# Mixture-of-experts stages: the gate applied to each expert's down product on the token side

**Profiler page.** How to read it: one execution, slowest core, us unless ns; L and a number is a source line. 1 busy time by engine, 2 the same in 40 slices (tenths; PEclk the granted TensorE clock), 3 DMA queues, 4 the chain that set the end, 5 groups by cost and what they waited for, 6 DMA issues and landing times.

```text
span 279.0 us, 4682 instructions; the slowest of 8 cores (274.8 to 279.0 us)
## 1 busy us (share of the span) xinstructions
PE 232.8 (83%) x1719; PEld 162.8 (58%) x1719; DVE 171.2 (61%) x511; ACT 155.6 (56%) x284; POOL 45.5 (16%) x63
## 2 busy tenths in 40 slices
PE   7789999958787989999994888858697898778865
PEld 2478599943344569999962454534344595345455
DVE  2737766997991673655556981285833344794493
ACT  3756797913586757779225365253467561556450
POOL 7000234760330004458200000000000000000000
PEclk9975999998999999999997799995999599999999
DMA  6999219981012000940000000000000000000000
GB/s 132 321 335 307 102 32 295 311 332 53 17 58 78 0 2 27 345 168 13 0 2 0 0 0 2 0 3 17 2 0 17 25 0 2 1 0 2 1 0 21
DMA packets 7104, 21.09 MB, mean 76 GB/s; under 512 B 1188, under 2 KB 3620, under 8 KB 6440
## 3 DMA queue, kind: packets, MB, share of 16 engines
q1 hardware_dynamic: 7080, 20.78, 23.4%
HBM read 19.99 MB, written 0.13 MB: 72 GB/s over the span
## 4 chain that ended last, share of the span: by engine, by line
PE 54%; DVE 28%; ACT 8%; issue 5%; DMA 2%; SPq 1%; DVEq 0%; ACTq 0%
PE ps L553 11%; PE ps L818 10%; DVE small L1378 8%; PE ps L1197 4%; PE ps L1237 4%; PE ps L1223 3%; PE ps L597 3%; PE ps L105 2%; PE ps L1172 2%; PE ps L793 2%; DMA consts<-in_consts 2%; ACT P L1337 1%; PE ps L1005 1%; PE ps L117 1%; PE ps L1246 1%
## 5 line engine op out<-in xcount | busy, mean ns | idle before, releaser
L1378 DVE TENSOR_REDUCE small<-ps 128x2 f32<-128x512 f32 x64 | 41.4, 687 | 5.2 <-PE ps L1197 5.0
L1337 ACT ACTIVATE P<-ps 128x1024 f32<-128x1024 f32 x32 | 31.4, 1021 | 22.1 <-PE ps L1223 22.0
L553 PE MATMUL ps<-x_hi,w_hi 128*128 128x256 f16 x129 | 35.8, 277 | 1.8 <-DVE P L892 1.3
L1197 PE MATMUL ps<-KZ,Qs 128*128 128x256 f16 x128 | 24.9, 295 | 13.7 <-DVE small L1378 8.2
L177 POOL TENSOR_TENSOR w_lo<-ring,w_hi 128x256 f16<-128x256 f32 (+2 forms) x25 | 28.1, 1140 | 48.6 <-ACT ring L168 38.6
L553 PE MATMUL ps<-x_lo,w_hi 128*128 128x256 f16 x129 | 35.9, 278 | 0.0
L553 PE MATMUL ps<-x_hi,w_lo 128*128 128x256 f16 x129 | 35.9, 278 | 0.0
L105 PE MATMUL ps<-NM 128*128 128x512 f16 x106 | 30.5, 421 | 4.8 <-DVE small L683 2.9
L818 PE MATMUL ps<-w_down,PH 128*128 128x128 f32 x224 | 30.2, 281 | 0.7 <-DVE PH L912 0.6
L818 PEld LDWEIGHTS ps<-w_down,PH 128*128 128x128 f32 x224 | 27.8, 195 | 1.8 <-DVE PH L912 1.2
L892 DVE SCALAR_TENSOR_TENSOR P<-ps,PL 128x512 f32<-128x512 f32 (+1 forms) x23 | 15.5, 679 | 17.5 <-PE ps L553 14.4
(11 more groups left out here) (279 smaller groups left out, 393.4 us busy)
## 6 DMA issues: line engine op xcount, KB each, us to landing
ring<-in_l1f_up SPq DMA_DIRECT2D x9, 512.0 KB, 5.8
w_down<-in_l1f_dn SPq DMA_DIRECT2D x1, 2304.0 KB, 19.2
ring<-in_l0f_up SPq DMA_DIRECT2D x4, 512.0 KB, 9.6
w_down<-in_l0f_dn SPq DMA_DIRECT2D x1, 2048.0 KB, 20.5
l0f_aux<-in_l0f_aux SPq DMA_DIRECT2D x1, 1108.0 KB, 14.0
gating<-in_gating SPq DMA_DIRECT2D x1, 1056.0 KB, 10.8
w_down<-in_l2f_dn SPq DMA_DIRECT2D x1, 1024.0 KB, 8.0
ring<-in_l2f_up SPq DMA_DIRECT2D x2, 512.0 KB, 6.7
```

Of the source, the lines that this page charges most:

```text
L553: ins = nc.tensor.matmul(out, w[:, at:at + P], x[:, :], start=(n == 0), stop=(n == 2))
L1197: ins = nc.tensor.matmul(k.ps[:, j % 2, t * N:(t + 1) * N], k.Qs[:, g, t * P:(t + 1) * P], k.KZ[:, self.group_keys(g), j, :], start=True, ...
L1337: nc.scalar.activation(k.P32[:, u % 4, :], s, ACT.Exp, scale=self.scale).then_inc(self.s_ex, 1)
L1378: nc.vector.tensor_reduce(self.mx[:, g % 2, :, j], k.ps[:, j % 2, :].rearrange("p (t n) -> p t n", t=T), X_AXIS, ALU.max).then_inc(self.s_ ...
```

**Timings so far.**

- median of 3 runs: 281.42 us (280.78 to 282.69)
- profiled execution: 280.75 us; span of its slowest core 279.0 us
- busy in the span: PE 232.8 us (83%), DVE 171.2 (61%), ACT 155.6 (56%), POOL 45.5 (16%)
- layer 1 experts, 93.80 to 141.80 us: PE busy 46.42, DVE 26.73, ACT 30.79, POOL 18.28; PEclk 1.00
- layer 2 experts, 213.80 to 234.30 us: PE busy 19.34, DVE 9.83, ACT 11.10; PEclk 0.83
- layer 3 experts, 264.30 to 279.00 us: PE busy 9.41, DVE 9.14, ACT 4.42; PEclk 1.00
- L892, 128x512: x18 in layer 1, mean 691 ns
- L948, 128x128 from PSUM: x2 in layer 1, mean 347 ns

**Reference program.**

```python
# layer 1: 32 experts + 4 shared blocks, hidden 128, top 4
h = silu(einsum('nd,ehd->neh', flat, gate_w)) * einsum('nd,ehd->neh', flat, up_w)
out = (sel * topk_scores[:, :, None]).sum(axis=1)       # sel = picked rows of h @ down_w
out = out + silu(flat @ sgate_w.T) * (flat @ sup_w.T) @ sdown_w.T
# layer 2: 8 experts, hidden 256, top 2
h1 = gelu(einsum('bsd,edf->ebsf', mla_out, w1) + b1[:, None, None, :])
h2 = einsum('ebsf,efd->ebsd', h1, w2) + b2[:, None, None, :]
y = hs + 0.3 * einsum('bse,ebsd->bsd', combine, h2)
# layer 3: 8 experts + 1 shared, hidden 128, top 2
hidden = square(relu(einsum('nd,ehd->neh', xf, w1)))
out = einsum('ned,ne->nd', hidden @ w2, we) + shared
# every layer
x = x + tanh(g_ffn[l]) * out
```

**Modification.** The one-hot products, the constant that holds them and its load, the turned fp16 gates and their split in two parts are gone. The down product of each gated expert has a PSUM place of its own (two 512-column banks in turn, one for a unit), with the tokens on the partitions, where the gate is one number for a partition. VectorE adds it to `x` by `scalar_tensor_tensor`, once for each token tile and expert. The layer's `tanh` is folded into the gates. Downs run 2 units behind ups everywhere; layer 1 has three PSUM places for ups. In layer 2 the output bias has a place of its own and is added ahead of the last units. In the attentions the turning of the third group comes after the last weighing.

```diff
-        for name, dst in (("gating", k.gating), ("l2m", k.w["l2m"]), ("l3x", k.w["l3x"]), ("l1f_dn", k.dn["l1f"])):
+        for name, dst in (("l2m", k.w["l2m"]), ("l3x", k.w["l3x"]), ("l1f_dn", k.dn["l1f"])):
...
+        nc.vector.tensor_copy(k.identh[:, :], k.ident).then_inc(k.s_identh, 1)
...
+        nc.vector.tensor_scalar(k.tanh_mix[:, :], k.tanh_g[:, 5:6], 0.3, None, ALU.mult)
...
-    LAGS = {"swiglu": (5, 4, 4), "gelu": (3, 2, 1), "relu2": (4, 4, 4)}
+    LAG = 2
...
-        self.ring = 2 if kind == "swiglu" else 4
-        self.LAG, *self.turn = self.LAGS[kind]
+        self.ring = 3 if kind == "swiglu" else 4
         self.RAW = self.LAG + 2
-        self.s_up, self.s_act, self.s_raw, self.s_bc, self.s_h, self.s_dn = [k.sem(f"{tag}_{n}") for n in (
-            "up", "act", "hidden", "gates_wide", "gated", "down")]
-
-        self.s_parts, self.s_Gtp, self.s_GT = k.gated_sems
-        self.at = ("l1f", "l2f", "l3f").index(tag) + 1
+        self.s_up, self.s_act, self.s_raw, self.s_dn, self.s_sum, self.s_Gtp, self.s_GT, self.s_b2 = [k.sem(f"{tag}_{n}") for n in (
+            "up", "act", "hidden", "down", "added", "gates_tp", "gates_T", "output_bias")]
         flat = k.P32[:, :, :].rearrange("p a b -> p (a b)")
         self.raw = [flat[:, i * 512:(i + 1) * 512] for i in range(self.RAW)]
-        self.gated = [k.PH_f32[:, i * 512:(i + 1) * 512] for i in range(2)]
         self.sg = [k.PL_f32[:, i * 512:(i + 1) * 512] for i in range(2)]
-        self.y = k.ps[:, 6:8, 0:D]
-        self.GTp = k.ps[0:2 * 32, 5, 384:512].bitcast(F16)
-        self.wide = lambda u: k.ps[:, 4 + u % 2, :]
+        banks = (6, 7) if kind == "swiglu" else (4, 6)
+        self.y = lambda u: k.ps[:, banks[u % 2], :]
+        self.scale = k.tanh_mix[:, 0:1] if kind == "gelu" else k.tanh_g[:, gi:gi + 1]
     def cols(self, u):
         return N * (2 if self.kind == "gelu" else len(self.units[u]))
...
     def banks(self, u):
         es = self.units[u]
         if self.kind == "swiglu":
-            return [(2 * (u % 2), [2 * e for e in es]), (2 * (u % 2) + 1, [2 * e + 1 for e in es])]
+            at = 2 * (u % self.ring)
+            return [(at, [2 * e for e in es]), (at + 1, [2 * e + 1 for e in es])]
         return [(u % 4, [2 * es[0], 2 * es[0] + 1] if self.kind == "gelu" else es)]
-    def downs(self, u):
+    def sums(self, u):
         es = self.units[u]
-        return [(2 * es[0] + i, i) for i in range(2)] if self.kind == "gelu" else [(e, i) for i, e in enumerate(es)]
+        if self.kind == "gelu":
+            return [[(2 * es[0] + i, i) for i in range(2)]]
+        if u in self.shared:
+            return [[(e, i) for i, e in enumerate(es)]]
+        return [[(e, i)] for i, e in enumerate(es)]
     def steps(self):
         return range(len(self.units) + self.LAG)
     def tensor(self, pe):
-        nc, k, f, L, U = self.nc, self.k, self.f, self.k.loads, len(self.units)
+        nc, k, f, U = self.nc, self.k, self.f, len(self.units)
         f.logits_tensor(pe, *((k.ln_T, self.ln + 1) if self.src is None else (self.src.s_out, 1)))
         pe.wait_ge(f.s_xh, f.at)
         pe.wait_ge(f.s_xl, f.at)
         for s in self.steps():
             if s < U:
                 self.ups(pe, s)
-            if s == self.turn[0]:
+            if s >= self.LAG:
+                self.down(pe, s - self.LAG)
+            if self.b2 is not None and s == self.LAG:
                 self.turn_gates(pe)
-                for u in self.shared:
-                    self.down(pe, u)
-                pe.wait_ge(self.s_GT, self.at)
-            u = s - self.LAG + 1
-            if 0 <= u < U and u not in self.shared:
-                n = self.gated_before(u)
-                if n >= 2:
-                    pe.wait_ge(self.s_h, n - 1)
-                es = self.units[u]
-                for i, e in enumerate(es):
-                    g = e - len(self.shared_experts())
-                    ins = nc.tensor.matmul(self.wide(n)[:, i * N:(i + 1) * N], k.one_hot[:, g * P:(g + 1) * P], k.GT2[:, :],
-                                           start=True, stop=True)
-                ins.then_inc(self.s_bc, 1)
-            u = s - self.LAG
-            if u >= 0 and u not in self.shared:
-                self.down(pe, u)
-        if self.b2 is not None:
-            for t in range(T):
-                ins = nc.tensor.matmul(self.y[:, t, :], k.GTf[0:8, t * P:(t + 1) * P], self.b2, start=False, stop=True)
-            ins.then_inc(self.s_dn, 1)
+            if self.b2 is not None and s == self.LAG + 1:
+                pe.wait_ge(self.s_GT, 1)
+                for t in range(T):
+                    ins = nc.tensor.matmul(k.ps[:, 7, t * P:(t + 1) * P], k.GTf[0:8, t * P:(t + 1) * P], self.b2, start=True, stop=True)
+                ins.then_inc(self.s_b2, 1)
     def down(self, pe, u):
         nc, k = self.nc, self.k
         if u == 0:
             pe.wait_ge(k.loads.s[self.tag + "_dn"], 16)
-        if u in self.shared:
+        if self.kind == "gelu":
+            pe.wait_ge(self.s_act, 2 * u + 2)
+        else:
             pe.wait_ge(self.s_raw, u + 1)
-            h = self.raw[u % self.RAW]
-        else:
-            n = self.gated_before(u)
-            pe.wait_ge(self.s_h, n + 1)
-            h = self.gated[n % 2]
-        for blk, i in self.downs(u):
-            last = u == len(self.units) - 1 and (blk, i) == self.downs(u)[-1] and self.b2 is None
+        if u >= 2:
+            pe.wait_ge(self.s_sum, u - 1)
+        h, y = self.raw[u % self.RAW], self.y(u)
+        for n, blocks in enumerate(self.sums(u)):
             for t in range(T):
-                ins = nc.tensor.matmul(self.y[:, t, :], h[:, i * N + t * P:i * N + (t + 1) * P], k.dn[self.tag][:, blk * P:(blk + 1) * P],
-                                       start=(u == 0 and i == 0), stop=last)
+                for blk, i in blocks:
+                    ins = nc.tensor.matmul(y[:, n * N + t * P:n * N + (t + 1) * P], h[:, i * N + t * P:i * N + (t + 1) * P],
+                                           k.dn[self.tag][:, blk * P:(blk + 1) * P], start=((blk, i) == blocks[0]),
+                                           stop=((blk, i) == blocks[-1]))
         ins.then_inc(self.s_dn, 1)
...
     def turn_gates(self, pe):
-        nc, k = self.nc, self.k
-        pe.wait_ge(self.s_parts, self.at)
+        nc, k, f = self.nc, self.k, self.f
+        pe.wait_ge(f.s_G, f.at)
         for t in range(T):
-            ins = nc.tensor.transpose(self.GTp[:, t * P:(t + 1) * P], k.G2[:, t, :], k.identh)
-        if self.b2 is not None:
-            for t in range(T):
-                ins = nc.tensor.transpose(k.ps[0:8, 5, t * P:(t + 1) * P], k.G[:, t, 0:8], k.ident)
+            ins = nc.tensor.transpose(k.ps[0:8, 5, t * P:(t + 1) * P], k.G[:, t, 0:8], k.ident)
         ins.then_inc(self.s_Gtp, 1)
...
-                        act.wait_ge(self.s_h, s - self.RAW + 1)
+                        act.wait_ge(self.s_dn, s - self.RAW + 1)
...
-            if s == self.turn[1]:
-                act.wait_ge(self.s_Gtp, self.at)
-                ins = nc.scalar.activation(k.GT2[0:64, :], self.GTp, ACT.Copy)
-                if self.b2 is not None:
-                    ins = nc.scalar.activation(k.GTf[0:8, :], k.ps[0:8, 5, 0:N], ACT.Copy, scale=1.0 / G_SCALE)
-                ins.then_inc(self.s_GT, 1)
+            if self.b2 is not None and s == self.LAG + 1:
+                act.wait_ge(self.s_Gtp, 1)
+                nc.scalar.activation(k.GTf[0:8, :], k.ps[0:8, 5, 0:N], ACT.Copy).then_inc(self.s_GT, 1)
...
-        if u >= self.RAW and u - self.RAW in self.shared:
+        if u >= self.RAW:
             dve.wait_ge(self.s_dn, u - self.RAW + 1)
-        nc.vector.scalar_tensor_tensor(self.raw[u % self.RAW][:, 0:n], k.ps[:, self.banks(u)[-1][0], 0:n],
-                                       1.0 / W_SCALE if u in self.shared else 1.0 / W_SCALE / G_SCALE,
+        nc.vector.scalar_tensor_tensor(self.raw[u % self.RAW][:, 0:n], k.ps[:, self.banks(u)[-1][0], 0:n], 1.0 / W_SCALE,
                                        self.sg[u % 2][:, 0:n], ALU.mult, ALU.mult).then_inc(self.s_raw, 1)
-    def gate(self, dve, u):
...
-    def split_gates(self, dve):
...
+    def add(self, dve, u):
+
+        nc, k, st = self.nc, self.k, self.k.dve_steps
+        dve.wait_ge(self.s_dn, u + 1)
+        last = u == len(self.units) - 1
+        for n, blocks in enumerate(self.sums(u)):
+            g = blocks[0][0] // 2 if self.kind == "gelu" else blocks[0][0] - len(self.shared_experts())
+            for t in range(T):
+                gate = self.scale if u in self.shared else k.G[:, t, g:g + 1]
+                ins = nc.vector.scalar_tensor_tensor(k.x[:, t, :], self.y(u)[:, n * N + t * P:n * N + (t + 1) * P], gate, k.x[:, t, :],
+                                                     ALU.mult, ALU.add)
+                if last and n == len(self.sums(u)) - 1 and self.done is not None:
+                    ins.then_inc(self.done, 1)
```

(95 more changed lines are left out.)

**Outcome.** Faster: a run takes 4.2% less time than it did.

The kernel took 269.91 us (median of 4 runs, 269.12 to 270.49) against 281.42 us for the kernel before (median of 3 runs, 280.78 to 282.69), 11.5 us less; the ratio is 0.958 (95% interval 0.953 to 0.964). A fourth run of the kernel before took 292.78 us: the chip has a slower state in which some runs fall, and only fast runs are compared here. The span of the slowest core fell from 279.0 to 267.8 us.

The account below looks back on a forecast made before the run. TensorE was taken to bound layer 1's experts and VectorE, after the change, layer 3's. Gains of 4.9 + 2.4 + 2.4 + 0.4 - 0.2 = 9.9 us gave 271.5 us, range 268 to 275.5.

Parts of the forecast that it names:

- Layer 1's experts: Layer 1's expert stage: products removed, third place for ups and less turning, minus added additions, give about 4.9 us.
- the two-place ring: Layer 1's start: a third place for ups fills TensorE's 1.32 us wait for the first hidden product.
- the products on top of it: Layer 1's gated units: removing 0.22 us of one-hot products from TensorE 16 times gives 3.5 us.
- a second pair of additions: Layer 1's last unit: added in four operations, so two pairs cost 0.6 us more than one.
- VectorE keeps up, narrowly: Layer 1's units: VectorE needs some 2.1 us with waits, under TensorE's new 2.20, so TensorE keeps the pace.
- Attentions: Four attentions: the last weighing starts when the probabilities are there, 0.6 us each, 2.4 us in all.
- Layer 2's experts: Layer 2's expert stage: products, gate wait, first turning and end bias go, an earlier addition costs 0.4: 2.4 us gained.
- Layer 3's experts: Layer 3's expert stage: VectorE becomes the limit, with three hidden products and 18 additions in about 7.7 us; 0.4 us gained.
- The way to a slower kernel: Layer 1: dependent additions don't overlap, VectorE needs 3.45 us a unit, kernel about 290 us; chance of slower 0.02.
- the other gains of 5.0: Outside layer 1: layer 2's experts 2.4, attentions 2.4, layer 3 0.4, less 0.2 us for two small start operations.

**Why the prediction was right.**

The main cause of the 11.5 us gained (281.42 to 269.91 us) is that work and waits left TensorE, which sets the time of the stages of experts in layers 1 and 2, and that VectorE, which took the work over, had room. In layer 1 the one-hot products are the largest part: with two products of the same size for each gated unit put back (and two PSUM places for ups), the stage took 50.18 us, and without them 47.24. VectorE was busy 38.1 of the stage's 46.0 us in the kernel after. The forecast was 9.9 us. The means of the stages shortened by 11.2 us in sum. The clock, which the forecast left out, gave 1.9 us of that and is why the gain came out larger; without it the stages gave 9.3 us. No term of the forecast covered it: that the clock moved the time this way, and by less than the range allowed, is luck.

- **Layer 1's experts.** Forecast 4.9 us, measured 4.40 (50.41 to 46.01 us on the mean of 8 cores). The pace was right: a unit went from 2.42 to 2.20 us. Put back alone, the two-place ring cost 1.23 us (forecast 1.3), and the products on top of it 2.93 (forecast 3.5); the two are 4.16 of the 4.40 us, and no run takes the rest apart. The step that was mis-sized is the end of the stage: a second pair of additions, 0.6 us, was counted against the gain, but not that the last downs must wait for a PSUM place. That wait is 0.67 us in the kernel after. With ScalarE's weight preparation moved earlier, the stage lost only 0.12 us, so it is mainly VectorE's row of twelve additions that sets the end.
- **VectorE keeps up, narrowly.** The forecast put VectorE at some 2.1 us a unit against 2.20 for TensorE. The chain shows TensorE alone up to the ups of the 17th of 18 units, and the additions have the assumed cost, 1.25 us for four. What the forecast did not see is ScalarE: near the end it also prepared weights, and the hidden products came 2.38 us apart (124.59, 126.97, 129.35 us) instead of 2.20. That is the lateness worth 0.12 us.
- **Attentions.** Forecast 2.4 us for starting the last weighing before the third group is turned; with that change alone the four attentions gave 2.2 us and the kernel went from 281.03 to 278.09 us. The one at full clock on all cores gave 0.65 us. In the whole change the four gave 2.1 us. The first (layer 1) gave less than with the order alone: on cores with about 1 us or less at half clock it took 26.7 against 26.4 us. VectorE's `reciprocal` behind the standard deviation started 0.36 us later than in the kernel before; no wait in the trace explains that, and the cause stays open. With layer 2's experts alone in the new form, a delay of 0.19 us stood at the next instruction instead, which hints at the place of the instruction in the program; no run tests it. The second (the first of layer 2) gave 0.35 us more than the order alone on cores of equal time at half clock: layer 1's last key products run before its last additions, and ScalarE is free when the next normalisation needs it. From that normalisation's first instruction to TensorE's first product on its result the time fell from 2.13 us in the kernel before to 1.81 us.
- **Layer 2's experts.** Forecast 2.4 us, measured 3.12 (21.32 to 18.20). At full clock the old form took 20.15 us and the new one 17.98, a gain of 2.17 us. The other 1 us is TensorE's clock.
- **Layer 3's experts.** Forecast 0.4 us, as VectorE becomes the limit. Without a slow stretch it was 17.85 to 17.47, 0.38 us; with those stretches the mean went from 18.83 to 17.48. VectorE is the limit indeed: from the third hidden product on, its row of three hidden products and 18 additions took 7.6 us without a pause, against 7.7 forecast.
- **The clock was left out of the sum.** By the granted clock, every core of the kernel before had 3.4 or 6.8 us at half clock (1.2 of 2.4 GHz) in layer 2's experts, and five had such a stretch in the last stage. In the kernel after, seven of eight have none in layer 2's. This gave 0.95 us in each of the two stages, 1.9 us in all; the other terms came out 0.6 us short of the forecast in sum, most of it in layer 1. It is not a property of the new form alone: with only the attentions' order changed, seven of eight cores had full clock in layer 2's old experts, and all eight had 3.4 us at half clock in layer 3's. The Trainium skill ("TensorE: Matmul & The Clock Gate", Part 1) says that the clock is judged in windows that run freely and are not tied to the kernel's start. The trace is in line with it, as the slow stretch moved from one stage to another when an earlier stage was shortened; with one profiled run of each, that the shortening moved it is not shown.

The way to a slower kernel, additions that each cost as much as an operation of 512 columns, did not come: four took 1.25 us, not 2.8. The 290 us given for it was also too low by its own numbers: 1.03 us more on each of 16 units is 16.5 us, and 281.4 + 16.5 less the other gains of 5.0 is some 293 us.

**What to carry to other kernels.**

Before work is moved from the limiting engine to another, add up both engines' time for one unit and then walk through the last units: the steady pace came out as summed, and what was missing stood at the end, where the consumer's row of work holds back the buffers of the producer. When a program's order on an in-order engine puts a step that waits for a copy ahead of a step that is ready, swap them; here that was worth 0.65 us in the attention that ran at full clock in both kernels, and 2.2 us over all four. Judge a change by stage lengths on cores at full clock, as the kernel's total mixes the change with where the slow stretches fall. An equal mean clock is not enough: with 3.4 us at half clock the same old stage of layer 2 took 20.36 us on one core and 21.80 us on another.

**What the runs showed of the hardware.**

- At full clock a stage's length is nearly the same on all cores: layer 1's experts took 50.41 or 50.42 us before and 46.00 to 46.02 after, layer 2's new experts 17.98 or 17.99 on the seven cores at full clock.
- What a slow stretch costs depends on what it hits, and not only on its length. In layer 2's old experts 6.8 us at half clock cost 1.3 us (20.15 to 21.48), while 3.4 us cost from 0.2 us (20.36) to 1.65 (21.80). In the new ones 6.8 us cost 1.75 (17.98 to 19.73), and 3.4 us cost from nothing (17.98, on three cores with two PSUM places in layer 1) to 0.3 (18.31). In layer 3's old experts 3.4 us cost 1.2 to 1.7 us (17.8 to between 19.0 and 19.5), and layer 3's new experts, where VectorE sets the time, took 17.44 to 17.48 us with 2.4 to 2.6 us of it, and 17.45 to 17.52 us with none.
- Two additions of 128 columns that read PSUM start 0.26 us apart and take 0.61 us together, though one takes 0.35 us; a dependent pair follows 0.64 us after the one before.
